# Linear-attention state in a fused attention and expert kernel: accumulated feature-major from wide matmuls and masked on VectorE, with the linear scores issued later in the unit

## Chip, cores and metric

The kernel runs on one core of a Trainium2 chip, as one program in one launch. The metric is the device time of that launch in microseconds (us). The kernel before was timed in 3 runs, and one more execution was profiled; everything that is read from a trace comes from that profiled one.

## What is computed

The input is x of shape (2, 1024, 128). A first layer norm feeds an attention block whose 16 heads (8 wide) run twice: as causal linear attention, with a running state, and as softmax attention over a window of 64 tokens. Both outputs are joined, projected and added back. A second layer norm feeds a router with 8 experts, of which each token takes 2. Cut to the part that matters here, the linear attention:

```
u     = q @ Wqf (and k @ Wkf), folded to 8 values a head, with a constant one ahead of them: 9 values
phi   = all 45 products u_i u_j, i <= j                      # per head, padded to 48 rows here
step(kv, ksum) for each chunk of 128 tokens:
    A    = (phi(q) phi(k)^T) * causal
    y    = A v + phi(q) kv ;   z = rowsum(A) + phi(q) ksum
    kv   = kv + phi(k)^T v ;   ksum = ksum + sum(phi(k))    # 45 x (8 + 1) a head
    out  = y / (z + 1e-6)
```

The state of a head is thus a block of 45 features by 9 columns (8 values and the sum). It starts from zero in each of the 2 sequences, and the state after the last chunk of a sequence is not needed.

## The kernel before

`build` first normalises and projects all tokens (TensorE lines 475 to 509) and writes split bf16 copies of queries and keys to DRAM. The stage that the change touches is the loop over NC = 16 chunks (`chunk`, one version for each engine), each of UNITS = 4 units. Unit n = 4 c + u covers 8 window heads of one 64-token half, and 4 linear heads. After the loop come the last router steps, and then 39 expert tiles (`run_steps`, lines 707 to 755), which the change does not touch.

Every engine runs its own instruction list in the order written, and semaphores tie them together. TensorE's order within unit n is:

- `window_scores(n + 1)` (L588): 8 bf16 matmuls with 64 output columns each, alternating between the two halves of the PSUM partitions. They wait until VectorE has taken the maxima of the unit before (`max_done`).
- `post` for u > 0: the output projection and router steps of earlier chunks (L525, L526, L556, L559, L566, L567, L569).
- in u = 3, the two transposes of the state (L629) into PSUM bank TR. They wait for ScalarE's copy `state_t` (L837) and for VectorE's `x1_ready` (L1067).
- window scores transposed (L637) and the row maxima subtracted through matmuls (L641). They wait for `mneg_ready`.
- in u = 0, `post`, four transposes (L541, L543).
- `linear_scores(n + 1)` (L600, four matmuls of 128 output columns; and L607, the feature projection `phi` of two units with 96 output columns, when n + 1 is even).
- `state` times `phiq` (L663, u even), 32 output columns each.
- in u = 0 and 1, the state update (L674): 8 fp32 matmuls, each with one head's values as the stationary operand (32 columns) and one head's 48 features moving. It accumulates in PSUM bank KV, values on the partitions.
- the masked linear scores times values (L680, after GpSimd's mask `amask_ready`), and the exponentials times values (L687, after ScalarE's `exp_done`): 32 output columns each.

In the profile an fp32 matmul is two MATMULs with two weight loads, an fp32 transpose one of each. "128\*32", "114\*64" and "128\*128" in a row are the active rows and the output columns of the array.

ScalarE turns the scores into exponentials (L832) and squares (L819, L822). In u = 2 it copies the accumulated state out of PSUM (L837), and in u = 3 the transposed state into `state` (L842, `state_done`). VectorE takes in each unit the maxima of the window scores (`maxima`, L1111), writes their negative in two bf16 parts (L1116, L1118, `mneg_ready`), then does its share of `post`, and in u = 1 `key_features` for the next chunk. GpSimd masks the squared scores (L1303), builds most of `phik` (L1258) and issues the scattered row writes (L1264). SyncE loads the next chunks' queries and keys (`load_stack`, L375 and L381).

`folded(c)` is false for the last chunk of each sequence (c = 7 and 15): these two leave the state update out, so 14 chunks have it.

Of the kernel before, what the change touches and what calls it, by code (L numbers as in the profile page):

```python
# [6 lines left out]
ALU = mybir.AluOpType  # L7
# [9 lines left out]
CH = 128  # L17
# [29 lines left out]
def constants():  # L47

    c = {}
    c["ident"] = np.eye(128, dtype=np.float32)  # L50

    feats = [(i, i + dl) for dl in range(UD) for i in range(UD - dl)]

    sums = np.zeros((KR, 2, PR), np.float32)
    for par in range(2):
        for r, (i, j) in enumerate(feats):
            for z in {i, j}:
                for s in range(3):
                    if z:
                        sums[s * HD + z - 1, par, par * FS + r] = 1.0  # L60
            if i == 0:
                sums[ROW_ONE, par, par * FS + r] = 1.0
    blk = np.arange(D) // HD
    c["blockdiag"] = (blk[:, None] == blk[None, :]).astype(np.float32)
    slots = np.zeros((128, 2 * H), np.float32)
    slots[:, :H] = EPS_LIN
    c["epslin"] = slots

    q, kap = np.arange(WINDOW), np.arange(CH)
    qrows = np.zeros((KR - KP, H, CH), np.float32)  # L70
    qrows[:WINDOW] = (q[:, None] == kap[None, :] % WINDOW)[:, None]
    qrows[WINDOW] = 1.0
    arows = np.zeros((KR - KP, H, CH), np.float32)
    arows[WINDOW + 1] = 1.0
    krows = np.zeros((KR - KP, H, CH), np.float32)
    krows[:WINDOW] = np.where((kap >= q[:, None]) & (kap <= q[:, None] + WINDOW), 0.0, BIG)[:, None]
    krows[WINDOW + 1] = 1.0
    valid = np.zeros((NC, H, CH), np.float32)
    valid[::T // CH, :, :WINDOW] = BIG
    c["iota8"] = np.tile(np.arange(E, dtype=np.float32), (128, 1))  # L80
    c["region0"] = np.tile(np.arange(E, dtype=np.float32) * REGION, (128, 1))
    c["tokid"] = (np.arange(CH)[:, None] + CH * np.arange(NC)[None]).astype(np.float32)
    pad = np.zeros((CH, ROW), np.float32)
    pad[:, D + E:] = TOPK * N + np.arange(CH)[:, None]
    c["padrows"] = pad
    c["tiles"] = np.arange(MORE, dtype=np.float32)[None]
    bf = mybir.dt.np(BF16)
    c["before"] = np.triu(np.ones((128, 128), np.float32), 1).astype(bf)
    c["ones"] = np.ones((128, 128), np.float32).astype(bf)
    c["sums"] = sums.reshape(KR, 2 * PR).astype(bf)  # L90
    c["qrows"], c["arows"], c["krows"] = (x.reshape(KR - KP, H * CH).astype(bf) for x in (qrows, arows, krows))
    c["valid"] = valid.reshape(NC, H * CH).astype(bf)
    c["identb"] = np.eye(128, dtype=np.float32).astype(bf)
    return c


def build(nc, ins, con, out):
# [12 lines left out]
    with ExitStack() as ctx:  # L110
# [12 lines left out]
        identb = sb("identb", [128, 128], BF16)  # L123
        sums = sb("sums", [KR, 2, PR], BF16)
        blockdiag = sb("blockdiag", [D, D])
        state_t = sb("state_t", [128, 2 * PR])
        epslin = sb("epslin", [128, 2 * H])
        norm_w = sb("norm_w", [D, 1])
        wq = sb("wq", [D, D])
# [123 lines left out]
        sq_ready, max_done, nh_done, mneg_ready = sem("sq_ready"), sem("max_done"), sem("nh_done"), sem("mneg_ready")  # L253
        a_ready, square_done, amask_ready = sem("a_ready"), sem("square_done"), sem("amask_ready")
        phi_ready, phisq_done, inter_done = sem("phi_ready"), sem("phisq_done"), sem("inter_done")
        us, ut_done, v1_ready, phik_ready, cross_ready, kv_ready, state_t_ready, state_turned, state_done, state_zeroed = (sem(n) for n in ("us", "ut_done", "v1_ready", "phik_ready", "cross_ready", "kv_ready", "state_t_ready", "state_turned", "state_done", "state_zeroed"))
        st_ready, exp_done, out_ready, evac_done = sem("st_ready"), sem("exp_done"), sem("out_ready"), sem("evac_done")
        t_out, t_cat, cat_copied, wout_ready = (sem(n) for n in ("t_out", "t_cat", "cat_copied", "wout_ready"))
        den_ready, rec_ready, att_ready = (sem(n) for n in ("den_ready", "rec_ready", "att_ready"))
# [56 lines left out]
                known.pop(j - 3, None)  # L316

        x_dram = ins["x"].rearrange("b (c p) d -> p (b c) d", p=CH)
        N_W, N_F, N_C, N_R, N_E = 3, 4, 3, 12, 10
        WRITES = 6  # L320
        QUARTER = 16 * len(RUNS)
        split = lambda n: ins[n].rearrange("(a e) f -> a e f", a=1).to_broadcast([128, E, ins[n].shape[1]])
# [17 lines left out]
        def _(sp):  # L340
# [5 lines left out]
            for p in range(2):  # L346
                sp.dma_start(qs[KP:KR, p], con["qrows"]).then_inc(s_in, 16)
                sp.dma_start(as_[KP:KR, p], con["arows"]).then_inc(s_in, 16)
                for w in range(2):
                    sp.dma_start(ks[KP:KR, p, w], con["krows"]).then_inc(s_in, 16)  # L350
            for dst, name in ((identb, "identb"), (sums, "sums"), (epslin, "epslin")):
                sp.dma_start(dst[:].rearrange("r a f -> r (a f)") if name == "sums" else dst[:], con[name]).then_inc(c_in, 16)

            def router_in():
# [115 lines left out]
        def _(pe):  # L470
# [57 lines left out]
            def post(c, u, p):  # L528
# [2 lines left out]
                    pe.wait_ge(r_in, 16 * N_R)  # L531
                if u == 0 and has[1]:
                    pe.wait_ge(evac_done, 2 * c)
                    if c < NC and folded(c - 1)[0]:
                        pe.wait_ge(state_done, folded(c - 1)[1] + 1)
                    if c > 1:
                        pe.wait_ge(x1_ready, c - 1)
                    if c > 2:
# [71 lines left out]
            def chunk(c, p, i):  # L610
                later, kf = folded(c)
                for u in range(UNITS):
                    n = c * UNITS + u
                    j, hf, pair = u // 2, u % 2, n // 2

                    if u < 3:
                        window_scores(n + 1, u + 1, p, i)
                    elif c < NC - 1:
                        window_scores(n + 1, 0, 1 - p, i + p)
                    if c and u:  # L620
                        post(c, u, p)
                    if later and u == 3:
                        pe.wait_ge(state_t_ready, kf + 1)
                        if c:
                            pe.wait_ge(x1_ready, c)
                        if c > 1:
                            pe.wait_ge(r_logit, c - 1)
                        for a in range(2):
                            t = nc.tensor.transpose(ps[0:PR, TR, a * CH:(a + 1) * CH], state_t[:, a * PR:(a + 1) * PR], ident[:])  # L629
                        t.then_inc(state_turned, 1)  # L630

                    pe.wait_ge(mneg_ready, n + 1)
                    if n:
# [10 lines left out]
                    if c and u == 0:  # L644
                        post(c, u, p)

                    if u < 3:
                        linear_scores(n + 1, u + 1, p)
                    elif c < NC - 1:
                        linear_scores(n + 1, 0, 1 - p)  # L650


                    bank = OUT0 + pair % 2
                    if u % 2 == 0:
                        pe.wait_ge(phisq_done, pair + 1)
                        if pair > 1:
                            pe.wait_ge(evac_done, pair - 1)
                        if c % (T // CH):
                            pe.wait_ge(state_done, folded(c - 1)[1] + 1)
                        elif c:  # L660
                            pe.wait_ge(state_zeroed, 1)
                        for g in range(4):
                            t = mm(ps[32 * g:32 * g + 32, bank, 0:CH], state[:, c % 2, j, 32 * g:32 * g + 32], phiq[:, pair % 2, g, :],  # L663
                                   start=True, stop=False, skip_group_check=True)
                        t.then_inc(inter_done, 1)
                    pe.wait_ge(v1_ready, c + 1)
                    if later and u < 2:
                        pe.wait_ge(phik_ready, kf + 1)
                        pe.wait_ge(cross_ready, kf + 1)
                        if u == 0 and kf:  # L670
                            pe.wait_ge(state_t_ready, kf)
                        for r in range(2):
                            for g in range(4):
                                t = mm(ps[32 * g:32 * g + 32, KV, u * PR + r * FS:u * PR + (r + 1) * FS], slot32(v1[:, p, 1], 8 * u + 4 * r + g),  # L674
                                       phik[:, p, 2 * (4 * u + g) + r, :], start=c % (T // CH) == 0 and u == 0 and r == 0, stop=True,
                                       skip_group_check=True)
                        t.then_inc(kv_ready, 1)
                    pe.wait_ge(amask_ready, n + 1)
                    for g in range(4):
                        mm(ps[32 * g:32 * g + 32, bank, 0:CH], slot32(v1[:, p, 1], 4 * u + g), amat[:, u % 2, g, :],  # L680
                           start=False, stop=True, skip_group_check=True)

                    pe.wait_ge(exp_done, n + 1)
                    for hh in range(8):
# [75 lines left out]
        def _(act):  # L760
# [61 lines left out]
                    a_(phiq[:, n // 2 % 2].rearrange("p g t -> p (g t)"), ps[0:PR, PHI, :], ACT.Square).then_inc(phisq_done, 1)  # L822

            def chunk(c, p):
                later, kf = folded(c)
                for u in range(UNITS):
                    n = c * UNITS + u
                    pair = n // 2
# [1 line left out]
                        post(c, u)  # L830
                    act.wait_ge(st_ready, n + 1)
                    a_(pmat[:, u % 2].rearrange("p g t -> p (g t)"), ps[:, ST, :], ACT.Exp).then_inc(exp_done, 1)  # L832
                    if later and u == 2:
                        act.wait_ge(kv_ready, 2 * kf + 2)
                        if kf:
                            act.wait_ge(state_turned, kf)
                        nc.scalar.copy(state_t[:], ps[:, KV, 0:2 * PR]).then_inc(state_t_ready, 1)  # L837
                    if later and u == 3:
                        act.wait_ge(state_turned, kf + 1)
                        if c:  # L840
                            act.wait_ge(inter_done, 2 * c)
                        nc.scalar.copy(state[:, (c + 1) % 2].rearrange("p a x -> p (a x)"), ps[0:PR, TR, 0:2 * CH]).then_inc(state_done, 1)  # L842
                    if c < NC - 1 or u < 3:
                        squares(n + 1, (u + 1) % 4)
                    if u % 2:
# [51 lines left out]
        def _(dve):  # L897
# [205 lines left out]
                    places(c - 2)  # L1103
                    weights_row(c - 2)

            def maxima(n, b):

                dve.wait_ge(sq_ready, n + 1)
                if not isinstance(n, int) or n:
                    dve.wait_ge(mneg_ready, n)  # L1110
                v.tensor_reduce(mrow[:], ps[:, SQ, :].rearrange("p (a k) -> p a k", k=CH), AX.X, ALU.max).then_inc(max_done, 1)  # L1111
                dve.wait_ge(max_done, n + 1)
                if not isinstance(n, int) or n > 1:

# [6 lines left out]
            def chunk(c, p, i):  # L1121
                later, kf = folded(c)
                for u in range(UNITS):
                    n = c * UNITS + u

                    if n < UNITS * NC - 1:
                        maxima(n + 1, (u + 1) % 2)
                    if c:
                        post(c, u, p, i)
                    if u == 1 and c < NC - 1:  # L1130
# [235 lines left out]
```

## Time and profile before

| what | us |
|---|---|
| median of 3 runs | 415.31 |
| lowest, highest | 413.63, 418.32 |
| time of the profiled execution | 415.31 |
| its span (first to last instruction) | 413.6 |

The span is what the trace covers; the remaining 1.7 us lie around it. Times in the rows below count from the start of the span. On TensorE the start of an instruction is measured and its end is modelled, so what a block of matmuls costs is best read from its start to the start of the next block.

### The profile page before, as it was taken

The page shows a single profiled execution, that of the slowest core. Times are in us where ns is not written, and L with a number is a line of the kernel's source. Part 1 is how long each engine was busy: PE and PEld are TensorE (multiplying, and loading weights), DVE is VectorE, ACT ScalarE, POOL GpSimd, SP SyncE. Part 2 cuts the span into 40 slices and gives each one's busy share as a digit, 9 for nine tenths or more (in the row PEclk, how much of TensorE's full clock was granted, in tenths as well). Part 3 has the DMA queues.
Part 4 walks back from the last instruction along what each step waited for, and adds up shares of the span by engine and source line. Part 5 has one row for each costly group of instructions (what it writes and reads, how often), then busy time and mean ns, then how long its engine had stood idle before and what let it go on. Part 6 is the DMA issues. An engine that isn't in the chain of part 4 may idle for free. (4 is left out here: it accounts for less than half of the span.)

```text
span 413.6 us, 15802 instructions
## 1 busy us (share of the span) xinstructions
PE 350.5 (85%) x5603; PEld 300.9 (73%) x5603; DVE 273.4 (66%) x1161; ACT 211.3 (51%) x574; POOL 211.5 (51%) x336
## 2 busy tenths in 40 slices
PE   0797796999999999999999951599999999999920
PEld 0265585888788777777787830499999999999820
DVE  4565654579899799999999756245555555555515
ACT  0366564566655666566556620165555555555410
POOL 5254544147655576676665554012566665566510
PEclk9999999899999999999999975599999999999985
DMA  7745997989877995453432000222333333333028
GB/s 200 188 119 89 166 248 137 153 136 155 182 178 182 179 147 129 103 130 75 79 83 63 19 23 29 70 67 98 139 119 117 121 120 131 124 117 117 18 62 245
DMA packets 91968, 50.19 MB, mean 121 GB/s; under 512 B 56874, under 2 KB 86220, under 8 KB 91890
## 3 DMA queue, kind: packets, MB, share of 16 engines
q1 hardware_dynamic: 88898, 44.45, 46.1%
q0 software_dynamic: 2272, 4.46, 3.5%
q8 instruction: 46, 0.75, 0.9%
q10 hardware_dynamic: 720, 0.26, 0.3%
q14 instruction: 32, 0.26, 0.2%
HBM read 29.50 MB, written 11.98 MB: 100 GB/s over the span
## 5 line engine op out<-in xcount | busy, mean ns | idle before, releaser
L1303 POOL TENSOR_SCALAR_AFFINE_SELECT amat<-amat 128x512 f32<-128x512 f32 x64 | 41.4, 646 | 74.3 <-ACT amat L819 73.6
L1333 POOL DMA_INDIRECT results<-qas,mrowid x39 | 38.2, 979 | 68.8 <-ACT qas L886 68.8
L832 ACT ACTIVATE pmat<-ps 128x512 f32<-128x512 f32 x64 | 38.4, 600 | 51.6 <-PE ps L641 51.4
L1111 DVE TENSOR_REDUCE mrow<-ps 128x4 f32<-128x512 f32 x64 | 43.8, 684 | 21.5 <-PE ps L588 21.2
L1186 DVE SCALAR_TENSOR_TENSOR qas<-ps,bcol,qas 128x128 f32<-128x128 f32 x78 | 26.4, 350 | 35.1 <-ACT qas L892 22.9
L874 ACT ACTIVATE qas<-ps,bcol 128x128 f32<-128x128 f32 x78 | 24.4, 363 | 39.1 <-PE ps L719 39.1
L1196 DVE SCALAR_TENSOR_TENSOR qas<-ps,bcol,qas 128x128 f32<-128x128 f32 x78 | 23.8, 346 | 28.3 <-ACT qas L874 21.0
L1264 POOL DMA_INDIRECT routed<-routed_row,slot x32 | 32.6, 1017 | 14.2 <-issue 5.8
L819 ACT ACTIVATE amat<-ps 128x512 f32<-128x512 f32 x64 | 38.5, 602 | 2.2 <-PE ps L600 1.7
L641 PE MATMUL ps<-identb,mneg 128*128 128x128 bf16 x512 | 39.6, 220 | 0.0
L1258 POOL TENSOR_TENSOR phik<-u_tok 128x128 f32<-128x128 f32 (+3 forms) x112 | 33.4, 328 | 3.1 <-DVE u_tok L938 3.1
L747 PE MATMUL ps<-qas,kv_tok 128*128 128x128 f32 x248 | 32.8, 275 | 0.0
L753 PE MATMUL ps<-qas,kv_tok 128*128 128x128 f32 x248 | 32.8, 275 | 0.0
L1328 POOL COPY kv_tok<-wgl 128x1024 f32 x31 | 32.5, 1050 | 0.0
L588 PE MATMUL ps<-ks,qas 114*64 114x128 bf16 x512 | 27.3, 227 | 5.0 <-issue 4.7
L753 PEld LDWEIGHTS ps<-qas,kv_tok 128*128 128x128 f32 x248 | 30.2, 192 | 0.0
L747 PEld LDWEIGHTS ps<-qas,kv_tok 128*128 128x128 f32 x248 | 30.1, 192 | 0.0
L641 PEld LDWEIGHTS ps<-identb,mneg 128*128 128x128 bf16 x512 | 30.1, 98 | 0.0
L687 PE MATMUL ps<-pmat,v 128*32 128x64 f32 x1024 | 26.6, 221 | 0.2 <-ACT pmat L832 0.2
L680 PE MATMUL ps<-amat,v 128*32 128x128 f32 x512 | 26.3, 276 | 0.1
L637 PE MATMUL ps<-qas,ks 114*128 114x64 bf16 x512 | 25.9, 194 | 0.0
L730 PE MATMUL ps<-w,qas 128*128 (+1 forms) x156 | 24.3, 278 | 1.6 <-DVE qas L1186 1.6
(172 smaller groups left out, 885.8 us busy)
## 6 DMA issues: line engine op xcount, KB each, us to landing
kv_tok<-w SPq DMA_DIRECT2D x31, 256.0 KB
qa_parts<-wgl SPq DMA_DIRECT2D x12, 256.0 KB, 3.4
ks<-k_parts SPq DMA_DIRECT2D x32, 96.0 KB
qas<-qa_parts SPq DMA_DIRECT2D x32, 96.0 KB
xin<-routed SPq DMA_DIRECT2D x39, 72.0 KB, 1.9
ks<-k_parts SPq DMA_DIRECT2D x32, 64.0 KB
qas<-qa_parts SPq DMA_DIRECT2D x32, 64.0 KB
w<-in_W SPq DMA_DIRECT2D x2, 1024.0 KB, 8.4
```

The costliest lines, as they stand in the source:

```text
L588: t = mm(ps[r:r + WINDOW, SQ, (hh // 2) * CH:(hh // 2 + 1) * CH], qs[:, p, h, j * WINDOW:(j + 1) * WINDOW], ks[:, p, j, h, :], start=True, ...
L641: t = mm(ps[:, ST, pr * CH:(pr + 1) * CH], mneg[:, u % 2, part, pr:pr + 1].to_broadcast([128, 128]), identb[:], start=False, stop=(part == ...
L747: t = mm(ps[:, G[h], 0:CH], w[:, r, half(h)], z[:, q, r, :], start=(r == 0), stop=(r == 1))
L753: t = mm(ps[:, L[h], 0:CH], w[:, r, F + h * 128:F + (h + 1) * 128], z[:, q, r, :], start=(r == 0), stop=(r == 1))
L819: a_(amat[:, u % 2].rearrange("p g t -> p (g t)"), ps[:, A, :], ACT.Square).then_inc(square_done, 1)
L832: a_(pmat[:, u % 2].rearrange("p g t -> p (g t)"), ps[:, ST, :], ACT.Exp).then_inc(exp_done, 1)
L1111: v.tensor_reduce(mrow[:], ps[:, SQ, :].rearrange("p (a k) -> p a k", k=CH), AX.X, ALU.max).then_inc(max_done, 1)
L1258: t = q.tensor_tensor(phik[:, p, :, at:at + w], u_tok[:, :, 0:w], u_tok[:, :, dl:UD], ALU.mult)
L1264: q.indirect_dma_start(routed, bass.IndirectOffsetOnAxis(slot[:, b, k:k + 1], 0), routed_row[:, b, :], None).then_inc(scattered[b], 16)
L1303: q.affine_select(out=amat[:, u % 2], in_=amat[:, u % 2], compare_op=ALU.is_ge, fill=0.0, base=0, pattern=[[0, 4], [1, CH]], channel_multi ...
L1328: q.tensor_copy(wbgl[:, (k + 1) % 2].rearrange("p k f -> p (k f)"), wgl[:, bass.ds(expert(1), 1)].rearrange("p a k f -> p (a k f)")).then_ ...
L1333: q.indirect_dma_start(results, bass.IndirectOffsetOnAxis(mrowid[:, m:m + 1], 0), yw[:, m, :], None, bounds_check=RESULTS - 1, oob_is_err= ...
```

## The change

State update. In every unit of the 14 chunks (not only in u = 0 and 1), and at the head of the unit, ahead of `window_scores`, TensorE issues two fp32 matmuls: the stationary operand is now the features of two heads (96 columns), and the moving one their values with the column of ones, 2 x 9 = 18 columns. The result lies in bank KV with features on the partitions, as `state` needs it, but holds also the products of one head's features with the other head's values. VectorE multiplies it with a constant mask of zeros and ones, `statemask`, while it copies it to `state`: one operation of 96 x 72 in u = 1 and one in u = 3, put between the maxima (L1111) and the first part of their negative (L1116). Both transposes (L629), both ScalarE copies (L837, L842), the tile `state_t` and their semaphores are gone. TensorE waits for VectorE (`state_done`) ahead of the new matmuls in u = 0 and 2. The waits of the transposes, for `x1_ready` among them, go with them.

Order. `linear_scores(n + 1)` moves behind L680, between the masked linear scores and the exponentials; before it stood ahead of L663. SyncE loads one more constant, `statemask`, between `sums` and `epslin`.

```diff
@@ constants
+    sm = np.zeros((PR, 4, 2, UD), np.float32)
+    for r in range(2):
+        sm[r * FS:(r + 1) * FS, :, r] = 1.0
+    c["statemask"] = sm.reshape(PR, 8 * UD)
@@ sync
-            for dst, name in ((identb, "identb"), (sums, "sums"), (epslin, "epslin")):
+            for dst, name in ((identb, "identb"), (sums, "sums"), (statemask, "statemask"), (epslin, "epslin")):
@@ tensor: post, u == 0
-                    if c < NC and folded(c - 1)[0]:
-                        pe.wait_ge(state_done, folded(c - 1)[1] + 1)
@@ tensor: chunk
+                    pe.wait_ge(v1_ready, c + 1)
+                    if later:
+                        pe.wait_ge(phik_ready, kf + 1)
+                        pe.wait_ge(cross_ready, kf + 1)
+                        if u % 2 == 0 and (kf or u):
+                            pe.wait_ge(state_done, 2 * kf + j)
+                        for g in range(2 * hf, 2 * hf + 2):
+                            at = 4 * j + g
+                            t = mm(ps[0:PR, KV, 2 * at * UD:2 * (at + 1) * UD], phik[:, p, 2 * at:2 * at + 2, :].rearrange("p h f -> p (h f)"),
+                                   v1[:, p, 1, j, :].rearrange("p (r x) -> p r x", r=2)[:, :, 32 * g:32 * g + UD],
+                                   start=c % (T // CH) == 0 and at == 0, stop=True, skip_group_check=True)
+                        t.then_inc(kv_ready, 1)
                     if u < 3:
                         window_scores(n + 1, u + 1, p, i)
...
-                    if later and u == 3:
-                        pe.wait_ge(state_t_ready, kf + 1)
-                        if c:
-                            pe.wait_ge(x1_ready, c)
...
-                        for a in range(2):
-                            t = nc.tensor.transpose(ps[0:PR, TR, a * CH:(a + 1) * CH], state_t[:, a * PR:(a + 1) * PR], ident[:])
-                        t.then_inc(state_turned, 1)
...
-                    if u < 3:
-                        linear_scores(n + 1, u + 1, p)
-                    elif c < NC - 1:
-                        linear_scores(n + 1, 0, 1 - p)
...
-                    if later and u < 2:
...
-                        for r in range(2):
-                            for g in range(4):
-                                t = mm(ps[32 * g:32 * g + 32, KV, u * PR + r * FS:u * PR + (r + 1) * FS], slot32(v1[:, p, 1], 8 * u + 4 * r + g),
-                                       phik[:, p, 2 * (4 * u + g) + r, :], ...)
-                        t.then_inc(kv_ready, 1)
                     pe.wait_ge(amask_ready, n + 1)
                     for g in range(4):
                         mm(ps[32 * g:32 * g + 32, bank, 0:CH], slot32(v1[:, p, 1], 4 * u + g), amat[:, u % 2, g, :],
                            start=False, stop=True, skip_group_check=True)
+
+                    if u < 3:
+                        linear_scores(n + 1, u + 1, p)
+                    elif c < NC - 1:
+                        linear_scores(n + 1, 0, 1 - p)
@@ scalar: chunk
-                    if later and u == 2:
...
-                        nc.scalar.copy(state_t[:], ps[:, KV, 0:2 * PR]).then_inc(state_t_ready, 1)
-                    if later and u == 3:
...
-                        nc.scalar.copy(state[:, (c + 1) % 2].rearrange("p a x -> p (a x)"), ps[0:PR, TR, 0:2 * CH]).then_inc(state_done, 1)
@@ vector: maxima(n, b, between), called with between=next_state
                 v.tensor_reduce(mrow[:], ps[:, SQ, :]..., AX.X, ALU.max).then_inc(max_done, 1)
+                if between:
+                    between()
                 dve.wait_ge(max_done, n + 1)
@@ vector: chunk
+                    def next_state():
+                        if not later or u % 2 == 0:
+                            return
+                        a = u // 2
+                        dve.wait_ge(kv_ready, UNITS * kf + u + 1)
+                        if c:
+                            dve.wait_ge(inter_done, 2 * (c - 1) + a + 1)
+                        grf = lambda x: x.rearrange("p (g r f) -> p g r f", g=4, r=2)
+                        v.tensor_tensor(grf(state[:, (c + 1) % 2, a])[:, :, :, 0:UD], grf(ps[0:PR, KV, 8 * a * UD:8 * (a + 1) * UD]),
+                                        grf(statemask[:]), ALU.mult).then_inc(state_done, 1)
```

## Rows read from the trace of the kernel before

**Rows 1.** Windows, one chunk: us, busy us of PE, PEld, DVE, ACT, POOL, clock, DMA, GB/s.

```profile
161.43:173.37 11.94, 11.63 (x285) 9.38 (x279) 10.90 (x49) 7.38 (x19) 7.79 (x17) 1.00 0.48 118
```

**Rows 2.** Timeline of PE, unit 0 of a chunk: start us, us, engine, line, operation.

```profile
170.50 0.41 PE L588 MATMUL ps<-ks,qas 114*64 114x128 bf16 x8
170.85 0.41 PE L637 MATMUL ps<-qas,ks 114*128 114x64 bf16 x8
...
172.07 0.39 PE L600 MATMUL ps<-qas,ks 114*128 114x128 bf16 x4
172.40 0.42 PE L663 MATMUL ps<-phiq,state 96*32 96x128 f32 x8
172.64 0.36 PE L674 MATMUL ps<-phik,v 128*32 128x48 f32 x16
172.81 0.40 PE L680 MATMUL ps<-amat,v 128*32 128x128 f32 x8
173.03 0.41 PE L687 MATMUL ps<-pmat,v 128*32 128x64 f32 x16
173.37 0.41 PE L588 MATMUL ps<-ks,qas 114*64 114x128 bf16 x8
```

**Rows 3.** Timeline of PE, second half of unit 1.

```profile
162.87 0.61 PE L641 MATMUL ps<-identb,mneg 128*128 128x128 bf16 x8
163.32 0.39 PE L600 MATMUL ps<-qas,ks 114*128 114x128 bf16 x4
163.54 0.59 PE L607 MATMUL ps<-qas,sums 114*96 114x512 bf16 x2
164.07 0.38 PE L674 MATMUL ps<-phik,v 128*32 128x48 f32 x16
164.26 0.40 PE L680 MATMUL ps<-amat,v 128*32 128x128 f32 x8
```

**Rows 4.** Timeline of PE, fp32 matmuls in unit 2.

```profile
165.16 0.49 PE L566 MATMUL ps<-wout,catT 128*128 128x128 f32 x2
165.49 0.39 PE L567 MATMUL ps<-wout,catT 128*128 128x128 f32 x2
165.71 0.29 PE L569 MATMUL ps<-wgate,catT 128*128 128x8 f32 x2
165.85 0.39 PE L637 MATMUL ps<-qas,ks 114*128 114x64 bf16 x8
```

**Rows 5.** Timeline of PE, places with a wait in units 1 to 3.

```profile
161.84 0.41 PE L556 MATMUL ps<-ident,att 128*128 128x128 f32 x2
162.47 0.33 PE L559 MATMUL ps<-ident,h 128*128 128x128 f32 x1 [0.21 <-DVE h L1051]
...
167.09 0.40 PE L680 MATMUL ps<-amat,v 128*32 128x128 f32 x8
167.38 0.43 PE L687 MATMUL ps<-pmat,v 128*32 128x64 f32 x16
167.74 0.41 PE L588 MATMUL ps<-ks,qas 114*64 114x128 bf16 x8
168.25 0.40 PE L629 MATMUL ps<-ident,state_t 128*96 128x128 f32 x2
168.49 0.40 PE L637 MATMUL ps<-qas,ks 114*128 114x64 bf16 x8
```

**Rows 6.** Windows, PE after the stall in chunk 1.

```profile
72.40:76.50 4.10, 3.99 (x56) 3.16 (x56) 1.02 (x3) 1.44 (x4) 0.02 (x1) 0.61 0.88 106
```

**Rows 7.** Timeline of PE at that stall, chunk 1 unit 3.

```profile
72.51 0.64 PE L588 MATMUL ps<-ks,qas 114*64 114x128 bf16 x8 [3.96 <-issue]
```

**Rows 8.** Timeline of DVE around unit 3.

```profile
167.87 0.28 DVE L1067 TENSOR_TENSOR x_all<-ps,xh 128x128 f32<-128x128 f32 x1
...
169.52 0.68 DVE L1111 TENSOR_REDUCE mrow<-ps 128x4 f32<-128x512 f32 x1
170.23 0.17 DVE L1116 TENSOR_SCALAR mneg<-mrow 128x4 bf16<-128x4 f32 x1
...
170.96 0.69 DVE L1111 TENSOR_REDUCE mrow<-ps 128x4 f32<-128x512 f32 x1 [0.36 <-PE ps L588]
...
172.38 0.18 DVE L1039 TENSOR_TENSOR zrec<-ps,epslin 128x32 f32<-128x32 f32 x1
```

**Rows 9.** Timeline of SyncE's queue at the start.

```profile
19.08 0.44 SPq L361 DMA_DIRECT2D bgate<-in_bgate  x1
25.09 0.68 SPq L367 DMA_DIRECT2D qa_parts<-wgl  x1
```

More of the change, by code:

```diff
@@ L125, in build @@
         blockdiag = sb("blockdiag", [D, D])
-        state_t = sb("state_t", [128, 2 * PR])
+        statemask = sb("statemask", [PR, 8 * UD])
         epslin = sb("epslin", [128, 2 * H])
@@ L255, in build @@
         phi_ready, phisq_done, inter_done = sem("phi_ready"), sem("phisq_done"), sem("inter_done")
-        us, ut_done, v1_ready, phik_ready, cross_ready, kv_ready, state_t_ready, state_turned, state_done, state_zeroed = (sem(n) for n in ("us", "ut_done", "v1_ready", "phik_ready", "cross_ready", "kv_ready", "state_t_ready", "state_turned", "state_done", "state_zeroed"))
+        us, ut_done, v1_ready, phik_ready, cross_ready, kv_ready, state_done, state_zeroed = (sem(n) for n in ("us", "ut_done", "v1_ready", "phik_ready", "cross_ready", "kv_ready", "state_done", "state_zeroed"))
         st_ready, exp_done, out_ready, evac_done = sem("st_ready"), sem("exp_done"), sem("out_ready"), sem("evac_done")
@@ L318, in build @@
         x_dram = ins["x"].rearrange("b (c p) d -> p (b c) d", p=CH)
-        N_W, N_F, N_C, N_R, N_E = 3, 4, 3, 12, 10
+        N_W, N_F, N_C, N_R, N_E = 3, 4, 4, 12, 10
         WRITES = 6
@@ L621, in chunk @@
                         post(c, u, p)
-                    if later and u == 3:
-                        pe.wait_ge(state_t_ready, kf + 1)
-                        if c:
-                            pe.wait_ge(x1_ready, c)
-                        if c > 1:
-                            pe.wait_ge(r_logit, c - 1)
-                        for a in range(2):
-                            t = nc.tensor.transpose(ps[0:PR, TR, a * CH:(a + 1) * CH], state_t[:, a * PR:(a + 1) * PR], ident[:])
-                        t.then_inc(state_turned, 1)
                     pe.wait_ge(mneg_ready, n + 1)
@@ L658, in chunk @@
                         if c % (T // CH):
-                            pe.wait_ge(state_done, folded(c - 1)[1] + 1)
+                            pe.wait_ge(state_done, 2 * folded(c - 1)[1] + j + 1)
                         elif c:
@@ L665, in chunk @@
                         t.then_inc(inter_done, 1)
-                    pe.wait_ge(v1_ready, c + 1)
-                    if later and u < 2:
[L668 to L671, printed above, removed]
-                        for r in range(2):
-                            for g in range(4):
-                                t = mm(ps[32 * g:32 * g + 32, KV, u * PR + r * FS:u * PR + (r + 1) * FS], slot32(v1[:, p, 1], 8 * u + 4 * r + g),
-                                       phik[:, p, 2 * (4 * u + g) + r, :], start=c % (T // CH) == 0 and u == 0 and r == 0, stop=True,
-                                       skip_group_check=True)
-                        t.then_inc(kv_ready, 1)
                     pe.wait_ge(amask_ready, n + 1)
@@ L824, in chunk @@
             def chunk(c, p):
-                later, kf = folded(c)
                 for u in range(UNITS):
@@ L832, in chunk @@
                     a_(pmat[:, u % 2].rearrange("p g t -> p (g t)"), ps[:, ST, :], ACT.Exp).then_inc(exp_done, 1)
-                    if later and u == 2:
-                        act.wait_ge(kv_ready, 2 * kf + 2)
-                        if kf:
-                            act.wait_ge(state_turned, kf)
-                        nc.scalar.copy(state_t[:], ps[:, KV, 0:2 * PR]).then_inc(state_t_ready, 1)
-                    if later and u == 3:
-                        act.wait_ge(state_turned, kf + 1)
-                        if c:
-                            act.wait_ge(inter_done, 2 * c)
-                        nc.scalar.copy(state[:, (c + 1) % 2].rearrange("p a x -> p (a x)"), ps[0:PR, TR, 0:2 * CH]).then_inc(state_done, 1)
                     if c < NC - 1 or u < 3:
@@ L1104, in post, with maxima @@
                     weights_row(c - 2)
-            def maxima(n, b):
+            def maxima(n, b, between=None):
                 dve.wait_ge(sq_ready, n + 1)
@@ L1124, in chunk @@
                     n = c * UNITS + u
+                    def next_state():
[8 more added lines that the diff above has]
+                                        grf(statemask[:]), ALU.mult).then_inc(state_done, 1)
                     if n < UNITS * NC - 1:
-                        maxima(n + 1, (u + 1) % 2)
+                        maxima(n + 1, (u + 1) % 2, next_state)
                     if c:
```

## The prediction

> **What bounds the kernel now.** I read the page first: its busy shares put TensorE ahead of every other engine, and its forty slices show TensorE near full both in the chunk loop and in the expert tiles behind it. The change touches only the loop, so the next view is the windows of one steady chunk. It takes 11.94 us, with TensorE busy 11.63 and VectorE 10.90, ScalarE and GpSimd under 8 [rows 1]. Two engines are close to the bound, so busy shares don't decide and I went to TensorE's timeline, block by block, taking the cost of a block as the distance to the start of the next.
>
> In unit 0 there is no wait at all: 170.50 to 173.37, 2.87 us of blocks standing one on the other [rows 2]. In the other units I find three waits. L559 starts 0.63 after L556 where three fp32 passes need about 0.25, so 0.38 is waiting for VectorE's `h2`. L680 to L687 takes 0.29 in unit 2 and 0.22 in unit 0: 0.07 for the exponentials. L588 to L629 takes 0.51 where L588 alone takes 0.35: 0.16 waiting ahead of the transposes [rows 2, 5]. Together 0.61 of 11.94: TensorE's own work, some 11.3 us, bounds the chunk. Work added to it costs time in full, once these 0.61 are used up.
>
> **What a block costs, beyond its matmuls.** The same block L600, four bf16 matmuls, takes 0.22 when L607 follows (128 columns, then 96) and 0.33 when L663 follows, which has 32 output columns [rows 2, 3]. L607 moves 2 x 512 columns in 0.53 ahead of a 32-column block; L641 moves as many in 0.45 ahead of L600 [rows 3]. So a step from wide (96 or 128 output columns) to 32 costs some 0.10. L588's eight matmuls of 128 moving columns alternate between the two column halves; run in pairs they need four times L641's 0.056, so 0.22, and the block takes 0.35 ahead of L637 [rows 2]: about 0.10 again. A unit has three such steps now: to 64 at L588, to wide behind it, to 32 ahead of L663 or L680. The three steps inside a class (L641 to L600, L663 to L674, L680 to L687) show no such gap, although each of these blocks also begins with a semaphore wait. I take 0.10 a step in any direction; narrow to wide at L680 to L600 is not in this trace, and lies between 0 and that 0.10.
>
> The Trainium skill, TensorEngine Tiling (Array Packing), Key Properties, says that a change of tiling mode drains TensorE while a change of tile within a mode does not. By that rule every new step between column widths has its drain, the unseen direction too, which speaks against this change. By the rows alone that one direction could be free, 0.10 x 63 = 6.3 us less.
>
> **Linear scores moved.** Before: wide L641, wide L600 (L607), then 32 to the end of the unit. After: wide L641, 32-column L663 and L680, wide L600 (L607), 32-column L687. The same matmuls, two more steps: 0.20 in each of 63 units = 12.6 us. Their results come about 0.5 later for ScalarE's square and GpSimd's mask, which are needed in the next unit, over 2 us on: nothing there. The exponentials have more cover than before, so the 0.07 goes.
>
> **State update.** Removed per chunk: L674, 0.17 in unit 0 and 0.19 in unit 1 [rows 2, 3], and L629, 0.24 [rows 5]: 0.60, over 14 chunks 8.4 us. Sixteen passes of L674 are this cheap because four column groups work side by side.
>
> Added in each of 56 units: two fp32 matmuls, so four passes, each with a weight load of 96 columns and only 18 moving columns, and one more step (32 to 96 to 64 where it was 32 to 64). The nearest row is L569: fp32, 128-column weights, 8 moving. Its two passes take 0.14, with the first load covered by L567's passes of 0.11 each; L566, behind a step where nothing covers its first load, takes 0.33 where L567 takes 0.22 [rows 4]. So one uncovered fp32 load of 128 columns is about 0.11, and 18 moving columns hide none of it. Scaled to 96 columns 0.08: 4 x 0.08 + 0.02 + 0.10 for the step = 0.44 a unit, 56 units = 24.6 us. Bounds: loads at 0.11 give 0.55 a unit; loads at 0.03, the distance at which L637's matmuls, with bf16 loads of 128 columns, follow one another (0.23 for eight), give 0.24 [rows 3, 4].
>
> The Trainium skill, TensorE: Matmul & The Clock Gate, LDWEIGHTS, gives the load as columns over 1.2 in ns, 80 ns for 96; the same page puts the floor of small matmuls, start to start, at about 25 ns. If only that floor held, the unit would cost 0.20 and the sum be some 12 us lower; L569's 0.14 for two passes says it doesn't.
>
> **Other engines.** ScalarE loses two copies a chunk, off the path. VectorE gains two operations of 96 x 72 from PSUM: between 0.18 (128 x 32) and 0.28 (128 x 128) [rows 8], so 0.23 each and 0.46 a chunk, to 11.4 busy. Below nothing it can't be: nothing is taken from VectorE. Queued behind it are L1116 and L1118, for which TensorE's L637 of the next unit waits. The wait that the change adds on TensorE, `state_done` at the head of unit 0: L1111 ends at 170.20 and L1116 starts at 170.23, so the mask would end near 170.45, and the next unit's L588 started at 170.50 [rows 2, 8]. That is tight with the chunk of today, but with TensorE's blocks 1.6 us longer per chunk by then it is early. Behind that wait would stand L588, and VectorE's maxima behind that (VectorE already idles 0.36 for L588 there [rows 8]). The extra constant takes one more issue on SyncE's queue, which then stands idle from 19.5 to 25.09 [rows 9]: nothing.
>
> **The sum.** 12.6 + 24.6 - 8.4 = 28.8 us of TensorE work. What lies beside waits: first, in chunk 1 unit 3, TensorE stands idle 3.96 us for the load of chunk 2's keys [rows 7], which is paced by SyncE's queue. The seven units before it carry 7 x 0.20 + 7 x 0.44 - 0.96 = 3.5 us, all hidden. Then the 0.61 a chunk: between L543 and L559 the work grows by 0.20 + 0.44 - 0.17 = 0.47, above the 0.38, and L629 with its wait is gone. I take 0.45 as the mean over the remaining 12 chunks with state update, since the early ones wait less: 5.4 us. That leaves 28.8 - 3.5 - 5.4 = 19.9. The profiled execution took 415.31, which is also the median shown: 415.3 + 19.9 = 435.2, say 435. Not in the sum: after the stall the granted clock is 0.61 over 4.1 us [rows 6], between the two levels of 1.2 and 2.4 GHz; a stall shortened to 0.5 us may spare that, up to 1.2 us.
>
> **Rivals.**
> - *The gaps belong to something else, and cheap loads* (faster). If the 0.10 came not from the width but from these particular blocks, moving the scores costs nothing, and four passes at 0.03 make 0.48 a chunk against 0.60 removed, with the 0.16 wait gone: 0.28 x 12 = 3.4 us less, 412. It decides where a state-update block takes under 0.15. For it: no trace shows narrow to wide. Against: three places agree on 0.10, and L569. Chance 0.07.
> - *Loads cheap, VectorE bound* (small loss). If TensorE's additions stay near 0.5 a chunk, VectorE's 0.46 sets the pace: 12 x 0.46 = 5.5 us, 421. For: 10.90 busy of 11.94. Against: both TensorE prices would have to be at their lower ends. Chance 0.10, and 0.05 more that it all cancels, within 1% of 415.
> - *A loop through the mask* (worse). TensorE waits twice a chunk for `state_done`, VectorE behind it for L588. At 0.3 a time it is 0.6 x 12 = 7 us on top, 442. It decides where VectorE, late from its router steps, finishes L1111 after TensorE's L687. For: a margin of 0.05 now. Against: the longer TensorE chunk gives VectorE 1 us of slack. Chance 0.10.
> - *The forecast*, 0.68.
>
> **Numbers.** 435 is the likeliest case. With loads at 0.03 the 49 units that count cost 0.20 less each: 425; with loads at 0.11 the time is 440 to 441. Both cheap loads and the unseen direction free would make 419, the loop on top of the forecast 442 and of the dearer loads more: 421 to 444 for 8 in 10, which takes in the second rival's 421 and leaves 412 and 415 out. A measurement of this kernel tells about 1% from no change. Faster 0.07, within 1% 0.05, slower 0.88.
>
> **What would show it.** In the profile after, a steady chunk of about 13.4 us, and TensorE without waits in it; 0.78 from L687 to the next L588 in units with state update, where it was 0.34; L680 to L600 0.30 or more where L680 to L687 was 0.22; four passes of the new block spread over 0.4; VectorE idle more than before, mostly for L588; the stall before chunk 2 near 0.5 us with the clock up. I am wrong if the new block takes under 0.2, if L680 to L600 stays at 0.22, or if TensorE waits at the head of units 0 and 2.

## The result, and the profile after

| | us |
|---|---|
| before, median of 4 runs | 415.88 (413.63 to 418.32) |
| after, median of 4 runs | 432.19 (430.95 to 432.80) |
| ratio | 1.0387, 95% interval 1.0323 to 1.0453 |
| profiled executions, before and after | 415.31 and 430.78 |

The changed kernel is 3.9% slower. The forecast was 435, in a range of 421 to 444. Ratios, here and below, are estimated from the single runs, without those that a slower state of the chip had lengthened, and so are not exactly the quotients of the medians. The experiments ran on two chips, and each is compared with the kernel before on its own chip.

I read the profile after in the same order as the one before: windows of one steady chunk (one of those that repeat with the same length), then TensorE's timeline in it.

The windows view of one steady chunk and of the two stretches about the old stall (us, busy us of PE, PEld, DVE, ACT, POOL with their instructions, granted clock, DMA share, GB/s):

```profile
165.33:178.66 13.33, 13.33 (x261) 10.19 (x260) 11.29 (x49) 7.34 (x19) 7.75 (x17) 1.00 0.46 114
68.00:72.40 4.40, 4.40 (x95) 3.47 (x95) 2.85 (x11) 1.57 (x3) 2.23 (x8) 1.00 0.93 98
72.40:76.50 4.10, 4.10 (x86) 3.02 (x88) 1.98 (x8) 2.67 (x8) 1.36 (x4) 1.00 0.50 75
```

The chunk of 11.94 us [rows 1] now takes 13.33, and TensorE is busy for all of it: 24 instructions fewer, 1.39 us more. The work of VectorE grew by 0.39 and ScalarE's shrank by 0.04. In the chunk loop from 85 us on the view of waits lists none on TensorE. VectorE waits 16.7 us for L590 (85 to 240 us), where it waited 6.8 for the same block (85 to 230 us in the kernel before). The stall of 3.96 us [rows 7] is gone, and with it the stretch at a clock of 0.61 [rows 6].

TensorE's timeline of units 0 and 1 (L590 is the old L588, L643 the old L637, L647 L641, L602 L600, L609 L607, L668 L680, L680 the old L687; L626 is the new state update):

```profile
165.33 0.41 PE L590 MATMUL ps<-ks,qas 114*64 114x128 bf16 x8
165.67 0.41 PE L643 MATMUL ps<-qas,ks 114*128 114x64 bf16 x8
165.92 0.61 PE L647 MATMUL ps<-identb,mneg 128*128 128x128 bf16 x8
166.37 0.39 PE L543 MATMUL ps<-ident,linT 128*128 128x128 f32 x2
166.59 0.38 PE L545 MATMUL ps<-ident,winT 128*128 128x128 f32 x2
166.91 0.43 PE L663 MATMUL ps<-phiq,state 96*32 96x128 f32 x8
167.15 0.41 PE L668 MATMUL ps<-amat,v 128*32 128x128 f32 x8
167.48 0.40 PE L602 MATMUL ps<-qas,ks 114*128 114x128 bf16 x4
167.81 0.43 PE L680 MATMUL ps<-pmat,v 128*32 128x64 f32 x16
168.17 0.51 PE L626 MATMUL ps<-v,phik 128*96 128x18 f32 x4
168.62 0.41 PE L590 MATMUL ps<-ks,qas 114*64 114x128 bf16 x8
...
169.03 0.41 PE L558 MATMUL ps<-ident,att 128*128 128x128 f32 x2
169.28 0.27 PE L561 MATMUL ps<-ident,h 128*128 128x128 f32 x1
169.39 0.40 PE L643 MATMUL ps<-qas,ks 114*128 114x64 bf16 x8
169.62 0.61 PE L647 MATMUL ps<-identb,mneg 128*128 128x128 bf16 x8
170.16 0.43 PE L668 MATMUL ps<-amat,v 128*32 128x128 f32 x8
170.52 0.40 PE L602 MATMUL ps<-qas,ks 114*128 114x128 bf16 x4
170.76 0.59 PE L609 MATMUL ps<-qas,sums 114*96 114x512 bf16 x2
171.28 0.43 PE L680 MATMUL ps<-pmat,v 128*32 128x64 f32 x16
```

The reader can take each price from the distance of two starts:

- L668, eight passes with 32 output columns, takes 0.33 ahead of L602 (167.15 to 167.48). Ahead of another 32-column block it took 0.22 [rows 2]. This is the step from narrow to wide that no row of before showed: 0.11.
- L647 takes 0.54 ahead of L668 (169.62 to 170.16) where it took 0.45 ahead of L600 [rows 3]; L602 takes 0.33 ahead of L680. That is 0.09 and 0.11 more than next to a block of its own width. L609 ahead of L680 takes 0.52, as L607 took 0.53 before.
- From L680 to the next L590 it is 0.81 (167.81 to 168.62), against 0.34 [rows 2]. L626 to L590 is 0.45 of it, L680 itself 0.36, 0.02 more than before. These 0.02 belong to the moved scores and not to the state update: with the scores in their old place the same block takes 0.34 ahead of the same L626, and with the state update elsewhere it still takes 0.36 (both in the experiments below).
- L558 to L561 is now 0.25 where L556 to L559 took 0.63 [rows 5]: the wait for `h2` has its cover. The waits of the exponentials and of the transposes are gone too.
- The blocks differ in number format as well as in width, but the gaps don't follow the format. L543 to L600 of the kernel before (below) goes from fp32 to bf16 among 128-column blocks and takes 0.21, what L567 takes ahead of another fp32 block [rows 4]. L600 to L607, L641 to L600 and L602 to L609, all bf16 among wide blocks, show no gap either, while L588 to L637, bf16 too but from 64 to 128 columns, has one.

The same stretch of unit 0 in the kernel before is slower at a place where I had read no wait:

```profile
171.09 0.61 PE L641 MATMUL ps<-identb,mneg 128*128 128x128 bf16 x8
171.58 0.44 PE L541 MATMUL ps<-ident,linT 128*128 128x128 f32 x2
171.86 0.38 PE L543 MATMUL ps<-ident,winT 128*128 128x128 f32 x2
```

L641 and L541 take 0.49 and 0.28 there. Their counterparts L647 and L543 in the changed kernel take 0.45 and 0.22, with blocks of the same widths around them.

VectorE's timeline in unit 3, with the mask where the change puts it:

```profile
176.73 0.68 DVE L1093 TENSOR_REDUCE mrow<-ps 128x4 f32<-128x512 f32 x1
177.34 0.22 DVE L1119 TENSOR_TENSOR state<-ps,statemask 96x72 f32<-96x72 f32 x1
177.47 0.15 DVE L1100 TENSOR_SCALAR mneg<-mrow 128x4 bf16<-128x4 f32 x1
...
179.12 0.69 DVE L1093 TENSOR_REDUCE mrow<-ps 128x4 f32<-128x512 f32 x1 [1.29 <-PE ps L590]
```

The mask takes 0.22 and ends at 177.56. TensorE's wait for it stands at the head of the next unit's L626, which starts at 178.21: 0.65 us to spare. VectorE then idles 1.29 us for L590, where it idled 0.36 [rows 8].

### The profile page after: what moved, and what is told of

It reads as the page before. It is cut to its first block and busy times, and to the rows that moved or that the text cites. A ratio compares the mean times of both kernels' runs of the same rounds, so it can differ in the third digit from the quotient of the medians.

```text
span 429.1 us, 15287 instructions
## 1 busy us (share of the span) xinstructions
PE 371.5 (87%) x5351; PEld 308.5 (72%) x5351; DVE 278.2 (65%) x1189; ACT 210.8 (49%) x546; POOL 210.9 (49%) x336
## 5 line engine op out<-in xcount | busy, mean ns | idle before, releaser
L647 PE MATMUL ps<-identb,mneg 128*128 128x128 bf16 x512 | 39.2, 219 | 0.0
L647 PEld LDWEIGHTS ps<-identb,mneg 128*128 128x128 bf16 x512 | 29.7, 98 | 0.0
L626 PE MATMUL ps<-v,phik 128*96 128x18 f32 x224 | 28.7, 243 | 0.4 <-POOL phik L1254 0.4
L680 PEld LDWEIGHTS ps<-pmat,v 128*32 128x32 f32 x1024 | 17.2, 109 | 16.0 <-ACT pmat L824 12.2
L680 PE MATMUL ps<-pmat,v 128*32 128x64 f32 x1024 | 27.6, 225 | 0.0
L626 PEld LDWEIGHTS ps<-v,phik 128*96 128x96 f32 x224 | 23.2, 163 | 5.9 <-issue 0.8
L590 PE MATMUL ps<-ks,qas 114*64 114x128 bf16 x512 | 26.5, 225 | 0.7 <-issue 0.7
```

The costliest lines, as they stand in the source:

```text
L626: t = mm(ps[0:PR, KV, 2 * at * UD:2 * (at + 1) * UD], phik[:, p, 2 * at:2 * at + 2, :].rearrange("p h f -> p (h f)"), v1[:, p, 1, j, :].re ...
L647: t = mm(ps[:, ST, pr * CH:(pr + 1) * CH], mneg[:, u % 2, part, pr:pr + 1].to_broadcast([128, 128]), identb[:], start=False, stop=(part == ...
L680: t = mm(ps[32 * g:32 * g + 32, bank, at:at + WINDOW], slot32(v1[:, p, j], 8 * hf + hh), pmat[:, u % 2, hh, :], start=False, stop=True, sk ...
```

## The experiments

Four kernels first took the two prices of the prediction, the step between column widths and the fp32 load, apart.

### Only the scores moved back

```diff
+                    if u < 3:
+                        linear_scores(n + 1, u + 1, p)
+                    elif c < NC - 1:
+                        linear_scores(n + 1, 0, 1 - p)
                     bank = OUT0 + pair % 2
...
                         mm(ps[32 * g:32 * g + 32, bank, 0:CH], slot32(v1[:, p, 1], 4 * u + g), amat[:, u % 2, g, :], ...)
-                    if u < 3:
-                        linear_scores(n + 1, u + 1, p)
-                    elif c < NC - 1:
-                        linear_scores(n + 1, 0, 1 - p)
```

> The changed kernel with linear_scores back where they stood before, ahead of the state's matmuls; the new state update stays. Mode-step theory: two of six steps between column widths go in each unit, 0.20 to 0.21 us a unit, so a steady chunk of 13.33 us becomes 12.5, and the time falls by 11 to 12.6 us from 432 to about 421. Rival (the place of the scores costs nothing, all of the loss is the state update): chunk stays at 13.3, time 432.

Measured: 421.27 us, 1.0132 of before (interval 1.0085 to 1.0179; before was 416.64 on that chip). The windows row of one chunk, and unit 0's timeline (L673 is here the masked scores, L668 the state, L681 the exponentials):

```profile
185.65:198.10 12.45, 12.45 (x260) 10.42 (x259) 10.69 (x49) 7.01 (x18) 7.74 (x17) 1.00 0.36 80
```

```profile
186.91 0.38 PE L545 MATMUL ps<-ident,winT 128*128 128x128 f32 x2
187.13 0.39 PE L602 MATMUL ps<-qas,ks 114*128 114x128 bf16 x4
187.45 0.43 PE L668 MATMUL ps<-phiq,state 96*32 96x128 f32 x8
187.69 0.40 PE L673 MATMUL ps<-amat,v 128*32 128x128 f32 x8
187.91 0.41 PE L681 MATMUL ps<-pmat,v 128*32 128x64 f32 x16
188.25 0.52 PE L626 MATMUL ps<-v,phik 128*96 128x18 f32 x4
188.69 0.41 PE L590 MATMUL ps<-ks,qas 114*64 114x128 bf16 x8
```

The masked scores take 0.22 again. The chunk is 0.88 shorter, 0.22 a unit on average, for the same matmuls in another order. From L545 to L626 unit 0 takes 1.34 (186.91 to 188.25), where the changed kernel takes 1.58 (166.59 to 168.17): 0.24. Unit 2 gains only 0.15, since its exponentials are waited for again (L673 to L681 takes 0.29 there). The theory held nearly to the size; the rival (432) is out.

### Only the scores moved, in the kernel before

The same edit in the other direction, on the kernel before.

> The kernel before with only linear_scores moved behind the masked scores; old state update with its transposes and copies. Mode-step theory: 0.20 us a unit of new work, of which the wait of 0.38 ahead of L559 and that of 0.07 for the exponentials hide some 0.3 a chunk; a steady chunk goes from 11.94 to 12.45 us, the time from 415 to about 422. Rival (the place costs nothing, or later scores even fill the wait for the exponentials): 415 or a little under.

Measured: 421.91 us, 1.0131 (1.0064 to 1.0197). The total is the expected one; the steady chunk is 12.24 us and not 12.45:

```profile
199.89:212.13 12.24, 12.20 (x285) 9.12 (x279) 11.08 (x48) 7.70 (x20) 7.74 (x16) 1.00 0.51 81
```

So the waits of the chunk of 11.94 us absorbed more of the new work than I had assumed: 0.54 of it if the work is 0.84 a chunk (0.21 a unit), 0.66 if it is the 0.24 a unit of the starts. In early chunks, which have less wait to give, the move cost more: 0.89 us in chunk 0 (9.83 to 10.72) and 0.86 in chunk 2 (11.24 to 12.10). The move alone accounts for about 5.3 us.

The last two experiments are the two halves of the change, each alone on the kernel before: the state update without the move, and the move without the state update. Each costs 1.3%, and 0.51 and 0.30 us in the steady chunk. Together they cost 3.9% and 1.39 us, 0.58 more than the sum of the two. The waits cover each half when it comes alone, but they can be spent only once.

### The state update among the wide blocks

```diff
-                    if later:                       # the block of L626, at the head of the unit
...
                     if u < 3:
                         window_scores(n + 1, u + 1, p, i)
                     elif c < NC - 1:
                         window_scores(n + 1, 0, 1 - p, i + p)
+                    if later:                       # the same block, behind window_scores
...
                     if c and u:
                         post(c, u, p)
```

> The changed kernel with only the new state matmuls moved behind window_scores, where a step from 64 to 128 columns stands anyway and 128-column blocks follow. Mode-step theory: one step of 0.10 us less a unit, nothing else; chunk 12.9 us, time down by 5 us to about 427. Rival (the block costs only its weight loads, wherever it stands): chunk 13.3, time 432.

Measured: 426.76 us, 1.025 (1.0182 to 1.0317). Its profiled execution took 431.24 us. TensorE idles 1.95 us in it for a load at the end of chunk 1, and the granted clock is 0.84 over chunk 1 and over chunk 2, so only the steady chunk is read from it:

```profile
181.11:194.04 12.93, 12.93 (x266) 9.91 (x259) 11.67 (x49) 7.33 (x18) 7.73 (x16) 1.00 0.46 118
```

```profile
183.61 0.40 PE L602 MATMUL ps<-qas,ks 114*128 114x128 bf16 x4
183.94 0.43 PE L680 MATMUL ps<-pmat,v 128*32 128x64 f32 x16
184.30 0.41 PE L590 MATMUL ps<-ks,qas 114*64 114x128 bf16 x8
```

0.40 a chunk less than the 13.33 of the changed kernel, 0.10 a unit, for a change of place alone: the block had cost a step besides its loads.

### Both moves

> Both moves at once: linear_scores back in their old place and the new state matmuls behind window_scores, so a unit has its old three steps again and only the weight loads of the new form are left. Mode-step theory: 13.33 - 0.84 - 0.40 = 12.1 us a chunk, time about 416 to 417, level with the kernel before. Rival (VectorE, with the mask in its chain, becomes the bound once TensorE is short again): chunk 12.4 or more, time 420.

Measured: 420.14 us, 1.0093 (1.0048 to 1.0139). This one I missed by 3 to 4 us, though the steady chunk is what the theory gave:

```profile
210.04:222.09 12.05, 12.05 (x266) 10.13 (x259) 10.88 (x49) 7.01 (x18) 7.76 (x16) 1.00 0.34 80
```

```profile
210.04 0.41 PE L590 MATMUL ps<-ks,qas 114*64 114x128 bf16 x8
210.39 0.51 PE L631 MATMUL ps<-v,phik 128*96 128x18 f32 x4
210.75 0.39 PE L643 MATMUL ps<-qas,ks 114*128 114x64 bf16 x8
```

The block takes 0.36 here, four loads and no step of its own. VectorE (10.88 busy of 12.05) does not set this chunk, so the rival's reason is out although its number, 420, came nearer. My error was to compare with the steady 11.94 us. By the windows view the 13 chunks from 76.52 to 229.98 us of the kernel before take 153.46 us, 11.8 on average, since the early chunks have less router work and less wait. Here the 13 chunks took 158.8: 12 at 12.05 and one without state update at 11.66 would be 156.3, and the other 2.5 lie in single longer chunks, one of 13.1 us right behind the load of chunk 2. In that one the granted clock is 0.90:

```profile
75.34:88.44 13.10, 13.10 (x262) 11.10 (x259) 8.62 (x37) 6.62 (x16) 4.66 (x12) 0.90 0.55 140
```

TensorE had idled 2.52 us at the end of chunk 1 for chunk 2's queries and keys, and its matmuls took longer up to 77.8 us (L647 1.02, and 0.61 four us later). So this chunk's 1.05 us above the steady one go with the clock; what made the others longer stays open.

### Streaming more columns through the same loads

```diff
-                            t = mm(ps[0:PR, KV, 2 * at * UD:2 * (at + 1) * UD], phik[...],
-                                   v1[:, p, 1, j, :].rearrange("p (r x) -> p r x", r=2)[:, :, 32 * g:32 * g + UD],
+                            t = mm(ps[0:PR, KV, 64 * at:64 * (at + 1)], phik[...],
+                                   v1[:, p, 1, j, :].rearrange("p (r x) -> p r x", r=2)[:, :, 32 * g:32 * g + 32],
...
-                        ... grf(ps[0:PR, KV, 8 * a * UD:8 * (a + 1) * UD]), grf(statemask[:]), ALU.mult)
+                        ... grf(ps[0:PR, KV, 256 * a:256 * (a + 1)])[:, :, :, 0:UD], grf(statemask[:]), ALU.mult)
```

> The changed kernel with 64 moving columns in each new state matmul in place of 18: the padded slots of 32 columns are streamed whole, the products of the padding land in columns of the bank that nobody reads. Weight-load theory (a pass costs its load of 96 columns, 0.085 us, and the moving columns run beside the next load): passes stay 0.085 us apart, only the last of a block shows, 0.04 us a unit, so 2 us: 434. Rival (a pass costs its moving columns plus a fixed part): 46 more columns in two-cycle fp32 passes are 0.038 us a pass, 8.5 us in all: 440.

Measured: 432.86 us, 1.0427 (1.0357 to 1.0497), with before at 416.85 on that chip; the chunk is 13.48 us:

```profile
180.31:193.79 13.48, 13.48 (x261) 10.19 (x261) 11.23 (x49) 7.34 (x19) 7.73 (x17) 1.00 0.46 115
```

```profile
183.15 0.55 PE L626 MATMUL ps<-v,phik 128*96 128x64 f32 x4
183.63 0.41 PE L590 MATMUL ps<-ks,qas 114*64 114x128 bf16 x8
```

0.48 for the block where it was 0.45: 3.6 times the moving columns for 0.15 us a chunk. So the block does not pay for its moving columns. That it pays for its loads is the reading that is left, though no run changed the number of columns in a load: rows speak for it, since a fixed price of 0.09 for every fp32 pass would make the 16 passes with 32-column loads, even four side by side, 0.36 long, and they take 0.17 [rows 2].

### The mask out of VectorE's chain

```diff
-                        maxima(n + 1, (u + 1) % 2, next_state)
+                        maxima(n + 1, (u + 1) % 2)
+                        next_state()
```

> The changed kernel with VectorE's mask operation moved from between the maxima and their negative to behind both parts of the negative. Theory (TensorE's own work bounds every chunk, VectorE has slack): chunk stays 13.33 us, time 432, within 1. Rival (the mask delays mneg_ready, for which TensorE waits, twice a chunk): 0.46 us a chunk less, 5 to 6 us, 426.

Measured: 431.51 us, 1.0371 (1.0309 to 1.0433). The chunk did not move:

```profile
165.24:178.57 13.33, 13.33 (x260) 10.19 (x260) 11.39 (x49) 7.34 (x19) 7.75 (x17) 1.00 0.46 112
```

The mask in the chain from maxima to `mneg` costs nothing here. Together with the 0.65 us to spare at `state_done` this rules out the two rivals that needed VectorE.

### The waits of the kernel before, without a step

The forecast had spent the 0.61 us of waits a chunk as cover. Could they have been filled for nothing?

```diff
-                    if c and u:
+                    if c and u > 1:
                         post(c, u, p)
-                    if later and u == 3:            # the transposes of L629, from here
...
-                    if c and u == 0:
+                    if c and u < 2:
                         post(c, u, p)
+                    if later and u == 3:            # to here, behind L641
...
@@ scalar: chunk
-                    if c:
+                    if c and u != 1:
                         post(c, u)
...
+                    if c and u == 1:                # behind the exponentials
+                        post(c, u)
```

> The kernel before, old state update and old order, with its two waits given cover: the post steps of unit 1 (L556, L559) and the state's transposes (L629) stand behind the row maxima's matmuls (L641), ahead of linear_scores, still among 128-column blocks; ScalarE takes unit 1's copy behind the exponentials. No step between widths is added. Theory (0.38 and 0.16 us a chunk were waits that the 11.94 us held, and no step is paid to fill them): steady chunk 11.4 to 11.5 us, time down 4 to 5 us, to about 411. Rival (VectorE, 10.90 of 11.94 busy, is the bound and the waits only show it): chunk 11.8 or more, time 415.

Measured in 12 runs: 414.78 us, 0.9971 of before (0.9938 to 1.0003): no difference that this measurement can tell. The waits view (100 to 230 us) shows no wait for `h2` any more, but others in its place, and the chunk lost 0.2 and not 0.5:

```profile
180.63:192.38 11.75, 11.45 (x279) 9.35 (x279) 10.96 (x48) 7.43 (x20) 7.76 (x16) 1.00 0.38 87
```

```profile
PE ps L588 <- DVE mrow L1112: 1.6, 7, 0.3
PE ps L627 <- DVE mneg L1119: 0.9, 2, 0.5
PE ps L566 <- DVE count L1022: 0.5, 1, 0.5
```

(The columns are who waited for whom, us in total, times, longest.) All three are waits for VectorE, which is busy 10.96 of 11.75 us. From 150 to 220 us the view lists a single wait of VectorE itself for another engine:

```profile
DVE mrow L1112 <- PE ps L588: 0.2, 1, 0.2
```

In the kernel before, the two engines share the bound, and the rival's reading of it was the better one. No version that I ran beats the kernel before clear of noise.

## Why the prediction was right

It named the place, the mechanism and nearly the size of both prices. Three sizes were off, and two of these errors cancel in large part, so that the total is nearer than its terms.

- **Scores moved, 0.20 a unit.** The mechanism held, the size was low: 0.24 in the starts, 0.22 on average by the experiment, and the unseen direction costs 0.11 and is not free. As the Trainium skill has it (TensorEngine Tiling (Array Packing), Key Properties), a change of tiling mode drains TensorE. The gaps of 0.09 to 0.11 of this trace agree, but what TensorE does in a gap is not seen in it.
- **State update, 0.44 a unit.** Right: 0.45 to the next block, of which 0.10 is the step (the move among wide blocks) and the rest the four passes with their loads (the 64 columns). By the Trainium skill's formula, column count over 1.2 ns (TensorE: Matmul & The Clock Gate, LDWEIGHTS), a load of 96 columns is an estimated 80 ns. Four passes in 0.36 us show 0.09 each, which is close.
- **What lay beside waits, 5.4 us: too small.** This is the term that missed. In the two profiled executions chunks 2 to 14 went from 153.46 to 171.02 us, 17.6 more. By the prices as measured the work in them is 47 blocks of 0.44 and 52 units of 0.24, less 12 chunks of 0.60: 26.0. So 8.4 us were absorbed. The prediction had read 0.61 of waits a chunk and none in unit 0, but L641 and L541 there take 0.10 more than in the changed kernel, and L559 takes 0.16 ahead of L637 where L561 takes 0.11. The steady chunk thus had about 0.75 us to give, and I had counted on 0.45 as the mean. For these chunks the work came out 2.1 us higher than the forecast's prices say and the cover 3.0 us higher. That the two nearly cancel is luck.
- **The stall, 3.5 of 3.96 us filled.** It is gone, and the low clock with it: what I left out of the sum as a gain of up to 1.2 us came. From the first block of the loop to chunk 2 it is 27.61 us before and 26.83 after, 0.8 less. The work in that stretch grew by 4.4 us at the forecast's prices (9 blocks of 0.44 and 8 units of 0.20, less 2 chunks of 0.60), so the forecast had it 0.9 longer: 1.7 us off.
- **The rest of the gap.** The profiled execution after enters the loop at 47.01 us and the one before at 48.91. The moved waits' kernel, whose code up to the loop is that of before, enters at 46.91, and the one with only the scores moved at 49.16. So this is spread between executions, not the change. Forecast +19.9; less 0.9 in chunks 2 to 14, 1.7 up to chunk 2 and 1.9 for the entry makes 15.4, and the profiled executions differ by 15.5, the medians by 16.3.
- **The rivals.** No loop through the mask formed, VectorE did not become the bound, and the gaps were a matter of width. Where the bound was shared was the kernel before, which I had called TensorE's: its waits are in good part VectorE's share. More TensorE work could use them; the one order that I tried did not save them.

## What to carry to other kernels

Count the steps between output-column widths in a TensorE program, not only its matmuls: here the place of one block alone was worth 0.22 us a unit and 11 us in all in the changed kernel, and 5.3 us in the kernel before, where waits covered part. A block with 96-column loads and 18 moving columns paid as much as with 64 moving columns, within 0.03 us; before replacing many narrow matmuls that run side by side by few wide ones, read the pass-to-pass distance of each kind from the trace. Waits on the busiest engine are cover for new work on it, but they are time to be saved only if the engine it waits for has slack of its own.

## What the runs showed of the hardware

- A step costs 0.09 to 0.11 us where the same block stands once with it and once without: 128 to 32 columns (L600, L647), 32 to 128 (L668) and 96 to 64 (L626, 0.45 against 0.36). Between 96 and 128 there is none. For 32 to 64 and 64 to 128 no block stands without its step; the estimates from other blocks' prices are about 0.12 (0.34 for L687, less the 0.22 that L680 takes for as many moving columns) and 0.13 (0.35 for L588, less 0.22).
- With the same code up to there, executions entered the chunk loop between 46.9 and 49.2 us, so a difference of 2 us between two single executions says little. Inside one trace the chunk is the better measure: nine chunks of the changed kernel took 13.33 us each.
- TensorE kept its clock of 1.00 where it worked through, and showed 0.61 over the 4.1 us that followed nearly 4 us of idling [rows 6, 7]. Idling of 1.95 and 2.52 us at the same place, in the two kernels with the state update among the wide blocks, was followed by lower clocks too: 0.84 and 0.90 over chunk 2.
